# Weight norms from matmuls of the weights' upper 16 bits ahead of the first tile of a fused embedding, attention and expert kernel

**Profiler page.** How to read it: one execution, slowest core, us unless ns; L and a number is a source line. 1 busy time by engine, 2 the same in 40 slices (tenths; PEclk the granted TensorE clock), 3 DMA queues, 4 the chain that set the end, 5 groups by cost and what they waited for, 6 DMA issues and landing times.

```text
span 2527.6 us, 44646 instructions
## 1 busy us (share of the span) xinstructions
PE 2421.4 (96%) x18052; PEld 1256.8 (50%) x18052; DVE 1901.5 (75%) x2724; ACT 1431.9 (57%) x1584; POOL 637.3 (25%) x700
## 2 busy tenths in 40 slices
PE   3689999999999999999999999999999999999996
PEld 1245555555555555555555555555555555555553
DVE  6677777777777777777777777777778777877775
ACT  4756666665654555555545554655465546554653
POOL 1014544441102321132113211322132212221200
PEclk9799999999999999999999999999999999999998
DMA  7000000000000000000000000000000000000000
GB/s 307 1 17 22 21 34 30 21 21 32 23 20 29 12 15 12 20 12 15 12 20 12 15 12 20 12 15 12 18 13 15 12 14 17 15 12 12 16 9 18
DMA packets 21781, 60.71 MB, mean 24 GB/s; under 512 B 2928, under 2 KB 11248, under 8 KB 20720
## 3 DMA queue, kind: packets, MB, share of 16 engines
q1 hardware_dynamic: 19440, 51.89, 5.4%
q0 software_dynamic: 2304, 8.39, 1.0%
HBM read 32.75 MB, written 27.53 MB: 24 GB/s over the span
## 4 chain that ended last, share of the span: by engine, by line
PE 72%; DVE 14%; issue 9%; ACT 3%; POOL 2%; DMA 1%; DVEq 0%; POOLq 0%; ACTq 0%
PE pj L1000 58%; PE ps_a L1008 4%; PE ps_t L994 3%; PE ps_t L986 2%; DVE area L514 2%; DVE stat L494 2%; PE ps_a L1009 2%; PE pj L1132 1%; PE ps_a L1111 1%; DVE area L712 1%; POOL area L401 1%; DVE area L595 1%; DVE area L519 1%; DVE area L715 1%; DVE area L691 1%
## 5 line engine op out<-in xcount | busy, mean ns | idle before, releaser
L1000 PE MATMUL pj<-area 128*128 128x512 f16 x9216 | 2037.6, 381 | 24.7 <-DVE area L595 17.0
L1000 PEld LDWEIGHTS pj<-area 128*128 128x128 f16 x9216 | 892.6, 98 | 1084.4 <-issue 47.3
L401 POOL TENSOR_TENSOR area<-area,smax 128x1024 f32<-128x1024 f32 x48 | 91.8, 1912 | 1282.4 <-DVE smax L676 1282.4
L860 ACT ACTIVATE area<-d_hi 32x1024 f16<-32x1024 f16 x384 | 403.2, 1050 | 7.2
L860 ACT ACTIVATE area<-area 32x1024 f16<-32x1024 f16 x380 | 400.6, 1054 | 9.3
L514 DVE STREAM_TRANSPOSE area<-pj 128x512 f32<-128x512 f32 x288 | 307.8, 1070 | 23.7 <-PE pj L1000 15.7
L519 DVE SCALAR_TENSOR_TENSOR area<-area,biasT 128x1024 f32<-128x1024 f32 x144 | 205.7, 1428 | 5.2
L845 ACT ACTIVATE area<-ps_a 128x512 f32<-128x512 f32 x192 | 114.4, 597 | 162.8 <-PE ps_a L1009 162.8
L655 DVE SCALAR_TENSOR_TENSOR area<-pj,fac,area 128x512 f32<-128x512 f32 x96 | 67.7, 746 | 175.8 <-PE pj L1132 175.7
L924 ACT ACTIVATE hsT<-ps_a 128x128 f16<-128x128 f16 x47 | 13.0, 277 | 317.5 <-PE ps_a L1127 317.5
L1008 PEld LDWEIGHTS ps_a<-area 128*128 128x128 f16 x3072 | 177.7, 96 | 15.4 <-issue 7.8
(11 more groups left out here) (177 smaller groups left out, 2202.3 us busy)
## 6 DMA issues: line engine op xcount, KB each, us to landing
out_rows<-area SPq DMA_DIRECT2D x48, 512.0 KB, 2.6
area<-in_wq SPq DMA_DIRECT2D x2, 2048.0 KB, 13.4
area<-in_wk SPq DMA_DIRECT2D x2, 2048.0 KB, 24.5
area<-in_wv SPq DMA_DIRECT2D x2, 2048.0 KB, 33.3
area<-in_wb SPq DMA_DIRECT2D x2, 2048.0 KB, 41.6
area<-in_craw SPq DMA_DIRECT2D x32, 128.0 KB, 2.1
power_tables<-area SPq DMA_DIRECT2D x8, 288.0 KB, 2.1
area<-power_tables SPq DMA_DIRECT2D x32, 72.0 KB, 1.9
```

Source lines behind the costliest of these rows:

```text
L401: g.tensor_tensor(out=p3, in0=p3, in1=srec[:, :, None].broadcast_to([P, 32, 32]), op=ALU.mult) .then_inc(S["pnorm"], 1)
L860: a.activation(diag[q, part, :, q], src[q, :].rearrange("p (t b) -> p t b", b=32), ACT.Copy)\
L1000: ins = t.matmul(dst, xT[:, x, k, :], w[:, k, y, HALF * half:HALF * (half + 1)], start=(k == 0 and a == 0), stop=(stop and k == KC - 1 and ...
```

**Old kernel.**

| what | value |
|---|---|
| median of three runs | 2528.7 us (2528.62 to 2529.46) |
| the profiled execution: its own time / its span | 2529.38 us / 2527.6 us |
| PE busy | 2421.4 us (96%) |
| DVE busy | 1901.5 us (75%) |
| ACT busy | 1431.9 us (57%) |
| POOL busy | 637.3 us (25%) |
| chain that ended last | PE 72%, DVE 14%, issue 9%, ACT 3%, POOL 2%, DMA 1% |
| PE busy in tenths, first six of 40 slices | 3 6 8 9 9 9 |

**Reference program.**

```python
h = tok(A_abslog, A_phase, x)                      # 64 x 64 rows of 1024, 2*Re(sum_n C_n A_n^t)
h = concatenate([h, embedding(x_txt)], axis=1)     # + 64 x 32 rows gathered from a table
# attention inside each row: 32 "heads" of 32 attend to each other
xl = layernorm(h)
q, k, v = xl @ wq.T + bq, xl @ wk.T + bk, xl @ wv.T + bv     # each reshaped to (.., 32, 32)
h = h + (softmax(q @ k.T / sqrt(32)) @ v).reshape(.., 1024)
# dense product plus a top-2 mixture of 8 LoRA experts of rank 8
xf = layernorm(h)
w = top2(softmax(xf @ gate_W.T))
h = h + xf @ W_base.T + einsum(einsum(xf, A) * w * 2, B)
```

**Modification.** ScalarE's sums of squares go. TensorE instead multiplies the bfloat16 upper halves of each raw weight with themselves (`gram`), 64 matmuls of 128x128 by 128x128 for a weight, summed in one PSUM tile; VectorE takes the diagonal and sums it along the partition (`trace_weight`), and one matmul with ones sums over the partitions (`total`). The grams of the k and v weights stand among the projection matmuls of the weight before; the one of the base weight stands behind the scores of tile 0. The coefficients of the token generator are computed ahead of tile 0's normalization, tile 1's normalization goes behind the three projections of tile 0, the second and third gather start after the first half of wq has landed, and ScalarE takes all eight upper parts of wq. The base weight is scaled and split in step 0 behind the row sums of the softmax, in two halves with an evacuation between them.

```diff
-ACT_CHUNKS = {"q": (0, 1, 2, 4, 6), "k": tuple(range(KC)), "v": tuple(range(KC)), "b": tuple(range(KC))}
-QKV_DOWN = 2.0 ** -21
+QKV_DOWN = 2.0 ** -16
-        ps_norm = (ps_a[:, D:2 * D], ps_t[:, :])
+        ps_norm = [(ps_a[:, D:D + P], ps_a[:, D + HALF:D + HALF + 1])] * 3 + [(pj[1][:, 0:P], pj[1][:, P:P + 1])]
...
             pool.wait_ge(S["c_idx"], 3)
-            for i in range(3):
+            gather(0)
+            pool.wait_ge(S["wq0_in"], 16)
+            for i in range(1, 3):
                 gather(i)
...
+            def trace_weight(name):
+                n = "qkvb".index(name)
+                dve.wait_ge(S["gram"], 2 * n + 2)
+                link(v.tensor_tensor(on_diag, ps_norm[n][0], ident, ALU.mult))
+                v.tensor_reduce(traces[:, n:n + 1], on_diag, AX.X, ALU.add).then_inc(S["traced"], 1)
+                dve.wait_ge(S["traced"], n + 1)
+
             def scale_weight(name):
                 n = "qkvb".index(name)
-                peaks(n + 1, NQ)
                 gb = gmax[:, n:n + 1].bitcast(I32)
-                link(v.tensor_reduce(gmax[:, n:n + 1], ps_norm[n == 3][:, HALF:HALF + NQ], AX.X, ALU.max))
+                dve.wait_ge(S["spread"], n + 2)
+                v.tensor_copy(gmax[:, n:n + 1], ps_norm[n][1]).then_inc(S["summed"], 1)
+                dve.wait_ge(S["summed"], n + 1)
...
-            def weight_lo(name):
+            def weight_lo(name, chunks=range(KC)):
                 n = "qkvb".index(name)
-                done = sum(len(ACT_CHUNKS[m]) for m in "qkvb"[:n])
-                for k in range(KC):
-                    if k in ACT_CHUNKS[name]:
-                        done += 1
-                        dve.wait_ge(S["whi"], done)
-                    else:
-                        n_dve[0] += 1
-                        dve.wait_ge(S["wlo"], KC * n + k - SHIFT + 1)
-                        v.tensor_scalar(wsplit[name][:, k, 0, :], stage(KC * n + k), up[:, n:n + 1], None, ALU.mult)                            .then_inc(S["whd"], 1)
-                        dve.wait_ge(S["whd"], n_dve[0])
+                for k in chunks:
+                    if k == KC - 1 and n < 2:
+                        trace_weight("qkvb"[n + 1])
+                    dve.wait_ge(S["whi"], KC * n + k + 1)
                     v.scalar_tensor_tensor(wsplit[name][:, k, 1, :], stage(KC * n + k), up[:, n:n + 1],
                                            wsplit[name][:, k, 0, :], ALU.mult, ALU.subtract).then_inc(S["wlo"], 1)
...
+            dve.wait_ge(S["al_in"], 16)
+            coefficients()
             first_norm(0, 0, "gather0", 16)
             norm_apply(0, 0, mv1, rs1, "rstd1", "xn1")
-            dve.wait_ge(S["al_in"], 16)
-            coefficients()
+            trace_weight("q")
             expert_weights()
+            scale_weight("q")
             split_lo(0, x1T, "x1_hi", "x1_lo")
-            first_norm(1, 1, "gather1", 16)
-            norm_apply(1, 1, mv1, rs1, "rstd1", "xn1")
-            scale_weight("q")
             weight_lo("q")
+            scale_weight("k")
             evac(0, 0)
             evac(0, 1)
...
+            first_norm(1, 1, "gather1", 16)
             dve.wait_ge(S["k_lo"], 1)
             evac(0, 4)
+            norm_apply(1, 1, mv1, rs1, "rstd1", "xn1")
             evac(0, 5)
             add_bias(0, 2)
...
-            scale_weight("b")
-            weight_lo("b")
+            def scale_base():
+                scale_weight("b")
...
             def step(j, s, ready, count, more=True):
...
                     shifted_scores(j)
+                    if first:
+                        trace_weight("b")
                     row_sums(j)
+                if first:
+                    scale_base()
+                    weight_lo("b", range(KC // 2))
                 if more:
                     evac(j + 1, 0)
+                if first:
+                    weight_lo("b", range(KC // 2, KC))
...
 ScalarE
-            sum_squares("q")
             weight_hi("q")
-            sum_squares("k")
             weight_hi("k")
             high_q(0)
             act.wait_ge(S["diag0"], 1)
             place_q_hi(0)
-            sum_squares("v")
+            weight_hi("v")
             act.wait_ge(S["biased"], 2)
             a.activation(kT2[:, 0, :], kvT, ACT.Copy).then_inc(S["k_hi"], 1)
-            weight_hi("v")
-            sum_squares("b")
             hi_of(1, x1T, "x1t_ps", "x1_hi", 6)
             high_v(0)
-            weight_hi("b")
...
 TensorE
+            def gram(n, h):
+                pe.wait_ge(S[f"w{'qkvb'[n]}{h}_in"], 16)
+                for c in range(KC // 2 * h, KC // 2 * (h + 1)):
+                    top = stage(KC * n + c).bitcast(BF16).rearrange("p (e s) -> p e s", s=2)[:, :, 1]
+                    for e in range(0, D, P):
+                        ins = t.matmul(ps_norm[n][0], top[:, e:e + P], top[:, e:e + P],
+                                       start=(c == 0 and e == 0), stop=(c == KC - 1 and e == D - P))
+                ins.then_inc(S["gram"], 1)
+
+            def total(n):
+                pe.wait_ge(S["traced"], n + 1)
+                t.matmul(ps_norm[n][1], ones, traces[:, n:n + 1], start=True, stop=True).then_inc(S["spread"], 1)
...
             spread(0, amax, 6)
+            gram(0, 0)
+            gram(0, 1)
             transposes(0, "xn1", "x1t_ps")
-            spread_norm(0)
+            total(0)
             pe.wait_ge(S["x1_lo"], 1)
             for w in range(3):
                 if w > 0:
                     pe.wait_ge(S["evac"], 2 * w)
                 for k in range(KC):
+                    if w < 2 and k in (2, 5):
+                        gram(w + 1, k // 4)
+                    if w < 2 and k == KC - 1:
+                        total(w + 1)
                     pe.wait_ge(S["wlo"], KC * w + k + 1)
...
-                if w == 0:
-                    transposes(1, "xn1", "x1t_ps")
-                if w < 2:
-                    spread_norm(w + 1)
...
             def step(j, make, tok, more=True):
...
                     scores(j, 0)
+                if first:
+                    pe.wait_ge(S["evac"], 6)
+                    gram(3, 0)
+                    gram(3, 1)
+                    transposes(1, "xn1", "x1t_ps")
                 if more:
                     pe.wait_ge(S["x1_lo"], j + 2)
-                if first:
-                    spread_norm(3)
...
                 if more:
+                    if first:
+                        total(3)
                     for u in range(3):
+                        if first and u == 1:
+                            pe.wait_ge(S["summed"], 4)
                         project(j + 1, u, None if first else 2 * j - 1)
```

More of the change, by code:

```diff
@@ L45 @@
 NTOK = NTILE - NTEXT
-NQ = 4
 RB = 8
@@ L106, in build_kernel @@
         hsf = sb("hsf", [P, NL], F32)
-        ssq = hsf[:, 0:4 * NQ].rearrange("p (n k) -> p n k", n=4)
+        traces = hsf[:, 0:4]
         peak, spot = hsf[:, 16:17], hsf[:, 24:32]
@@ L169, in build_kernel @@
         assert RB * TW == 2 * MB and 6 * MB + 2 * NROW <= 1936
-        dump = prob.bitcast(BF16)
+        on_diag = mul[:, 0:P]
         tab_dram = nc.dram_tensor("power_tables", [P, NROW, TW], F32, kind="Internal").ap()
@@ L187, in build_kernel @@
         c_small c_idx c_ph c_abs c_one c_coef t_chain t_ang t_abs t_sin t_done
-        amax turned spot spread sumsq scale whi whd wlo neg diag0 experts
+        amax turned spot spread gram traced summed scale whi wlo neg diag0 experts
         sv_done tokgen_ps h_tok stat1 rstd1 xn1 x1t_ps x1_hi x1_lo
@@ L382, in _ @@
             pool.wait_ge(S["c_idx"], 3)
-            for i in range(3):
+            gather(0)
+            pool.wait_ge(S["wq0_in"], 16)
+            for i in range(1, 3):
                 gather(i)
             rstd(0, "stat1", mv1, rs1, "rstd1")
-            rstd(1, "stat1", mv1, rs1, "rstd1")
             pool.wait_ge(S["experts"], 1)
@@ L395, in _ @@
                 pool.wait_ge(S["dq_lo"], r + 1)
+            rstd(1, "stat1", mv1, rs1, "rstd1")
             def step(j, text, tok, make):
@@ L478, in peaks @@
                 dve.wait_ge(S["turned"], turn_no + 1)
-                link(v.tensor_reduce(peak[0:n], ps_norm[turn_no == 4][0:n, 0:P], AX.X, ALU.max))
+                link(v.tensor_reduce(peak[0:n], ps_a[0:n, D:D + P], AX.X, ALU.max))
                 v.tensor_scalar(spot[0:n, 0:n], ident[0:n, 0:n], peak[0:n], None, ALU.mult).then_inc(S["spot"], 1)
@@ L580, in scale_weight @@
                 ins.then_inc(S["scale"], 1)
-            def weight_lo(name):
+            def weight_lo(name, chunks=range(KC)):
                 n = "qkvb".index(name)
-                done = sum(len(ACT_CHUNKS[m]) for m in "qkvb"[:n])
-                for k in range(KC):
-                    if k in ACT_CHUNKS[name]:
-                        done += 1
-                        dve.wait_ge(S["whi"], done)
-                    else:
-                        n_dve[0] += 1
```

(63 more changed lines are left out.)

**Forecast.** TensorE is busy without a gap from 140 us, so the start of tile 0's second attention product counts. Removed 28 us (12 and 16), given back 12 us: 16 us less, 2512.5 us, range 2499 to 2522.

**Outcome.** Run time stayed within half a per cent, down by 0.4%.

The kernel after took 2518.4 us (median of six runs, 2517.78 to 2520.63) against 2528.66 us before: 10.3 us less, ratio 0.996 with a 95% interval of [0.9948, 0.9972]. The profiled execution took 2517.78 us, its span 2516.0 us, 11.6 us less than before.

A forecast was written before the change was run, and what follows sets the result against it.

The forecast's parts named there:

- What bounds the stretch: TensorE is busy without a gap from 140 us; what counts is when tile 0's second attention product can start, before 140.2 us.
- ScalarE's squares of wv: Four squares of 1.91 us each lay on the chain of waits; removing them was to save 8 us.
- The start of wq: First rest of wq, with normalization of tile 1 and coefficients moved away: near 29.5 us instead of 41.5 us, 12 us earlier.
- The grams: Three grams between projection chunks or behind tile 0's scores give back about 4 us each, 12 us.
- the estimate of 60 to 110 ns: Time of one 128-column gram matmul, by the clock, from 59 ns for 64 columns; 4 to 7 us a weight.
- The base weight's squares: ScalarE's four squares of the base weight lay on the chain of waits; removing them was to save 8 us.
- The deferred split of the base weight: Moved from ahead of the scores' shift to behind the row sums, still ahead of the second attention product: no gain by itself.
- The slower way out: Reading every second 16-bit word takes some 280 ns a matmul, about 70 us on TensorE, near 2555 us; slower 0.05.

**Why the prediction was right in direction and too large by six microseconds.**

**What bounds the stretch.** The prediction took the kernel as saturated by TensorE from 140 us on, so that only the start of tile 0's second attention product could move. That held to within 1.2 us. The rest of the probabilities, which that product waits for, started 12.5 us earlier (139.01 to 126.50 us), and the time fell from 2528.7 to 2518.4 us. The profiled span fell by 11.6 us: the last 37 us of the span, behind the last such start, are not full, and the kernel after needed 1.2 us more there. Below, the way to the 12.5 us is cut into stages at five starts on VectorE: the first rest (lower part) of wq, of wk and of wv, the rest of tile 1's normalized operand, and the rest of the probabilities.

**The main cause.** ScalarE's squares of wv stood alone on the path between the k projection and wv's split. Putting near-empty squares of wv (64 of the 2048 columns of each piece) into the kernel before, and changing nothing else, gave 6.6 us (2522.07 us); the prediction had 8. The lines of the kernel before that show it are VectorE's wait for the turned squares, the longest of VectorE's waits from 60 to 90 us (waited for, us, times, longest), and TensorE's:

```profile
DVE hsf L479 <- PE ps_a L1030: 11.7, 1, 11.7
...
PE ps_a L1030 <- ACT area L816: 7.9, 1, 7.9
```

The chain behind VectorE's wait leads to the ACT squares. In the kernel after, ScalarE starts on wv's upper parts as soon as the scale is there. It no longer makes the upper part of k ahead of them, and its first upper part of wv is ready before VectorE needs it, where VectorE had waited 2.16 us for it before. No run separates this; by the traces it is worth another 2.15 us: from the evacuation of k (81.11 us in the kernel with near-empty squares, 72.76 us after) to wv's first rest it was 5.30 us, and then 3.15 us. The 6.82 us by which near-empty squares shortened the stage from wk to wv, these 2.15 us and 0.26 us make up the stage's 9.23 us. The gram of wv costs what GpSimd's, ScalarE's and the small turning matmuls' work cost there before: from wk's first rest to that evacuation it was 18.88 us with near-empty squares and 18.62 us with the gram.

The second cause is the order of VectorE's work ahead of wq. Moving the coefficients ahead of tile 0's normalization and tile 1's normalization behind wq's split, with the squares kept, started wq's first rest 5.6 us earlier and gave 3.7 us (2525.37 us against 2529.07). The grams take back what they last, about 12 us in all, and the rest of the stages' gains pays for them.

**The start of wq: forecast 12 us earlier, measured 8.0.** The prediction counted all that left, but not what stayed in line: the scaling of the small expert weights still stands ahead, and the gram of wq, which the prediction put at nothing, ends only at 23.55 us, 3.1 us after the weight's second half has landed; VectorE stood idle for 2.7 us until then. Another 1.8 us went to GpSimd. The timeline of the kernel after:

```profile
28.71 3.51 POOL L387 MEMSET area<- 128x4096 f32 x1 [8.71 <-DVEq L616]
...
30.24 2.02 DVE L586 TENSOR_SCALAR biasT<-biasT,up 128x32 f32<-128x32 f32 x1
```

VectorE's scaling of 32 elements takes 2.02 us here and 0.24 us for wk: it ends at 32.26 us, as GpSimd's zeroing of 4096 does at 32.22. Before, the zeroing (33.49 to 36.99 us) fell on tile 1's normalization instead, which took from 33.56 to 37.53 us, 3.97 us against 0.81 for the same instruction on tile 0. The Trainium skill, SBUF — State Buffer, section "SBUF: two separate sides", calls the port pair that VectorE and GpSimd share an exclusive lock: of a VectorE instruction in a two-port mode and a GpSimd instruction, the one that starts first holds it to its end. The trace agrees for these two instructions, which end 0.04 and 0.54 us behind the zeroing; VectorE's one-column instructions from 28.74 to 30.20 us ran at 0.14 to 0.16 us each while the zeroing went on.

**The grams: forecast three of about 4 us on the path, measured 4.3, 3.9 and 3.6.** With every gram matmul issued twice, the stages with the grams of wk, wv and the base weight grew by these amounts, and the time by 10.9 us. This term of the sum held. The way to it did not: the prediction took 32 matmuls of 64 columns in 1.9 us as 59 ns each, but 32 of 32 columns are interleaved with them in the same 1.9 us, so the 64 took 30 ns each on average:

```profile
L1008 PE MATMUL ps_a<-area 128*128 128x64 f16 x32 | 1.9, 190 | 0.0
L1009 PE MATMUL ps_a<-area 128*128 128x32 f16 x32 | 1.9, 178 | 0.0
```

A gram matmul of 128 columns took 98 to 106 ns ahead of wq's split and 60 ns behind tile 0's scores (3.85 us / 64); the estimate of 60 to 110 ns was met by luck: 59 ns for 64 columns would have made it about 118 ns for 128, and 30 ns about 60.

**The base weight's squares: forecast 8 us, measured 0.1 to 1.4.** This is the step that failed. The prediction saw 8 us of ScalarE squares on the chain of waits and subtracted them whole. The v projection, its evacuation and its bias ended 0.7 us before the squares let go. With near-empty squares of the base weight the stage from wv to tile 1's operand was 17.55 us instead of 17.66, and the time 2527.6 us, within noise of before. In the trace of the kernel before with VectorE's two moves alone the v projection was 0.7 us shorter, and VectorE waited 1.4 us for the squares; 1.4 us is the most that a trace shows. With a gram put on TensorE in front of tile 1's transposes, the stage grew by 4.81 us instead of shrinking by 4. Putting the transposes first shortened the stage by 4.15 us and gave 2512.07 us, 6.3 us below the kernel after; of the rest, 0.6 us had come about ahead of the stage and 1.3 us are in the last tile's product, which this order does not touch. What had been hidden work on ScalarE became exposed work on TensorE.

**Where the two errors met.** The prediction gave the stage from wk to wv a gain of 4 us net and it gave 9.2; it gave the stage from wv to tile 1's operand a gain of 4 us, and it lost 4.8. The stage from wq to wk was given a loss of 4 us and gained 0.5. There a gram came in as well (3.67 us of the chain of waits), but the scale of wk is now ready before the projection has ended: the last six matmuls of the q projection left the chain, and from the end of the projection's part of it to wk's first rest there were 4.8 us instead of 7.1, without the turning matmuls and without ScalarE's first upper part. No run tests that by itself. Stage by stage the prediction had 12, -4, 4, 4 and 0 us, and measured were 8.0, 0.5, 9.2, -4.8 and -0.4. That the total came within its range was luck in part: errors of up to 9 us of both signs cancelled.

**The deferred split of the base weight: forecast no gain, measured about 1 us.** With the split put back ahead of the scores' shift the kernel took 2519.87 us, 1.5 us above the kernel after, the stage up to the rest of the probabilities 1.06 us longer; the runs of the two kernels overlap, so the times do not show it apart from their scatter. The step held.

**The slower way out.** The prediction feared that reading every second 16-bit word would make a gram matmul take some 280 ns, and put the time then near 2555 us; by its own sum, with 28 us removed and all of some 72 us on the path, it is 2572 us. The traces rule it out: 32 matmuls behind the first projection chunks took 1.84 us, 57.5 ns each. The Trainium skill, TensorE: Matmul & The Clock Gate, section "Wait — 56ns, not 53.3ns?", gives 106.7 ns for 128 columns at 1.2 GHz and 55.6 ns at 2.4 GHz. The durations agree with both levels, with 106 ns (3.40 us / 32) for the first half of wq's gram and 57.5 ns, although these reads skip every second word. The profile's granted clock reads 0.59 for the second half (97.5 ns), but 1.00 for the first; only the duration puts the first half at the lower level.

**What to carry to other kernels.**

A piece on the chain of waits is worth its length only if nothing else ends just behind it: for each piece that is to go, look up when the other inputs of the instruction behind it were ready, and subtract only the difference. Moving work from an engine that waits anyway to the engine whose queue feeds the next stage can turn a hidden cost into an exposed one; then place it behind the instruction that others wait for, as the transposes ahead of the gram did: they shortened their stage by 4.15 us, and the time fell by 6.3 us. When two lines of the profile interleave, divide the stretch by the instructions of both. Where the work that hides a piece varies from trace to trace, as the v projection did between 12.07 and 13.45 us, one trace gives the price of the hidden piece only to within that.

**What the runs showed of the hardware.**

Twice the work took the same wall time where it closed a gap. The gram of wq, 64 matmuls in two halves with a wait between them, ended at 23.5 us at 98 to 106 ns a matmul; with 128 matmuls back to back it ended at 23.6 us at a mean of 78 ns, and the last 66 of them took some 55 ns each. For its second half (20.40 to 23.60 us) the granted clock was 0.59, near the lower of the two levels (1.2 of 2.4 GHz); with the gap closed it was 1.00 for 20.00 to 23.60 us.

The clock was lost again ahead of every projection of tile 0. In the kernel after, the first twelve 512-column matmuls of the q projection took 4.29 us at a granted clock of 0.63, and the twelve behind its second gram 2.59 us on the chain, after a stretch at 1.00 (41 to 47 us). Ahead of the k and v projections TensorE waited 4.8 and 6.0 us; the first twelve matmuls of k took 4.20 us at 0.65, and the v projection ran at 0.79. For the q projection, TensorE had waited 9.9 us before the first of these lines and not at all before the last:

```profile
34.90 4.29 PE pj L1001 x12
39.20 1.84 PE ps_a L1041 x32
41.03 3.88 PE pj L1001 x18
44.92 1.83 PE ps_a L1041 x32
46.75 2.59 PE pj L1001 x12
```

In the stretch of 100 to 120 us the kernel after still had a granted clock of 0.76, with TensorE waiting 7.9 us until VectorE had summed the diagonal of the base weight's gram. Whether summing it earlier would give the clock back was not tried.

The end of the span is open to the clock as well. The same 45 matmuls of the last tile's base product took 10.55 to 11.89 us in the traces of the eight kernels, less where the clock rose earlier (granted 0.84 in the first 4.6 us of the shortest, 0.56 of the longest). No change at the start of the span explains these 1.3 us, and whether they belong to a kernel or to an execution is open.
